# Attention with routed experts on one core: token biases in unit 5, Q rotated ahead of the reciprocals, two bank users moved to the ends of their units

## The diff under test

On ACT, `scaled` and `normed` of element `i + 3` move from unit 2 to units 6 and 7. On DVE, the token biases that they need move from unit 1 to unit 5, and the rotation of Q in unit 3 moves ahead of the reciprocal and the normalization. On TensorE, the second transposition of maxima (unit 1) goes behind the weighing of its unit, and the values (unit 2) go behind the weighing and the maxima. No operation is added or taken away.

```diff
 # ACT
-                    if u == 2 and has(i + 3):
-                        scaled(act, i + 3)
-                        normed(act, i + 3)
...
+                    if u == 6 and has(i + 3):
+                        scaled(act, i + 3)
+                    if u == 7 and has(i + 3):
+                        normed(act, i + 3)
 # TensorE
                     if has(i):
                         scores(pe, i, par, u)
-                    if u == 1 and has(i):
-                        turn_maxima(pe, i, par, 1)
-                    if u == 2 and has(i) and has(i + 1):
-                        values(pe, i + 1)
...
                         weigh(pe, i - 1, 1 - par, UNITS - 2 + u)
+                    if u == 1 and has(i):
+                        turn_maxima(pe, i, par, 1)
...
                         maxima(pe, i + 1, 1 - par, u - 2)
+                    if u == 2 and has(i) and has(i + 1):
+                        values(pe, i + 1)
 # DVE
-                    if u == 1 and has(i + 3):
+                    if u == 5 and has(i + 3):
                         token_biases(dve, i + 3)
...
                     if u == 3 and has(i) and has(i + 2):
                         latent_normed(dve, i + 2)
+                        rotate(dve, i + 2, MISC, q_pe, q_tmp, q_sum)
...
-                    if u == 3 and has(i) and has(i + 2):
-                        rotate(dve, i + 2, MISC, q_pe, q_tmp, q_sum)
```

## The computation

```python
x = x + _L0_xattn_ref(_layernorm(x), ctx, ctx, ...)     # not touched
y = rmsnorm(_layernorm(x), norm1_w)
q = (y @ Wq.T).reshape(b, t, 16, 8).transpose(0, 2, 1, 3)
latent = layernorm(y @ Wdkv.T, ln_g, ln_b)              # 64 features
k = (latent @ Wuk.T)...; v = (latent @ Wuv.T)...        # split like q
q, k = apply_rope(q), apply_rope(k)
scores = where(causal, q @ k.T / sqrt(8), -inf)
x1 = _layernorm(x) + (softmax(scores) @ v) @ Wo.T
x1 = x1 + moe(rmsnorm(x1, norm2_w), ...)                # best of four experts
out = x + x1
```

## Where the time went without the edit

| | us |
|---|---|
| median of 3 runs | 345.17 (342.58 to 345.6) |
| the profiled execution, its own time | 347.48 |
| its span | 345.5 |
| TensorE matmul busy in the span | 283.0 (82%) |
| TensorE weight loads busy | 200.5 (58%) |
| DVE busy | 209.2 (61%) |
| POOL busy | 165.0 (48%) |
| ACT busy | 122.0 (35%) |
| mean granted clock of TensorE | 0.911 of full speed |

### Profiler output for the unedited kernel

One profiled execution on the slowest core, in us unless ns is written; L12 is line 12 of the kernel. 1 busy time (PEld: TensorE's weight loads), 2 busy tenths in 40 slices (PEclk: granted clock), 3 DMA queues, 4 the chain that ended last, 5 costly groups with the idle time before them and its releaser, 6 DMA issues. The chain is left out here.

```text
span 345.5 us, 6512 instructions
## 1 busy us (share of the span) xinstructions
PE 283.0 (82%) x1896; PEld 200.5 (58%) x1912; DVE 209.2 (61%) x549; ACT 122.0 (35%) x290; POOL 165.0 (48%) x342
## 2 busy tenths in 40 slices
PE   1668967877998998898798798899999826888893
PEld 1423464523766666666566576667667612787882
DVE  3867543574565966974864964975837751355651
ACT  1022114234436437246237245335244310333330
POOL 8588323124335346248138327336274651166663
PEclk9999955765899999999899899999999978699997
DMA  8900030210011010011011011011000004223210
GB/s 263 384 21 1 12 98 0 61 40 25 0 38 26 4 47 13 14 44 40 11 36 47 4 37 56 3 43 49 0 26 9 32 30 116 82 81 88 84 41 17
DMA packets 19164, 17.50 MB, mean 51 GB/s; under 512 B 2736, under 2 KB 17072, under 8 KB 19008
## 3 DMA queue, kind: packets, MB, share of 16 engines
q1 hardware_dynamic: 15216, 8.84, 9.5%
q10 hardware_dynamic: 2544, 5.16, 4.3%
q0 software_dynamic: 1376, 3.16, 2.8%
HBM read 8.77 MB, written 4.29 MB: 38 GB/s over the span
## 5 line engine op out<-in xcount | busy, mean ns | idle before, releaser
L651 POOL TENSOR_SCALAR_AFFINE_SELECT arena<-arena 128x256 f32<-128x256 f32 x128 | 52.5, 435 | 101.3 <-ACT arena L530 101.2
L812 PE MATMUL PS<-arena,vst 128*128 128x256 f32 x256 | 83.0, 407 | 2.5 <-POOL arena L651 2.5
L530 ACT ACTIVATE arena<-PS 128x768 f32<-128x768 f32 x64 | 51.8, 810 | 59.6 <-PE PS L798 59.4
L1193 DVE TENSOR_REDUCE mx<-PS 128x4 f32<-128x1024 f32 (+1 forms) x48 | 58.6, 1222 | 23.5 <-PE PS L833 22.5
L814 PEld LDWEIGHTS PS<-arena,vst 128*128 128x128 f32 x256 | 50.4, 197 | 7.4
L814 PE MATMUL PS<-arena,vst 128*128 128x128 f32 x256 | 50.7, 281 | 0.0
L812 PEld LDWEIGHTS PS<-arena,vst 128*128 128x128 f32 x256 | 40.5, 197 | 10.0 <-issue 5.0
L1179 DVE RECIPROCAL iv<-avs 64x128 f32<-64x128 f32 x32 | 30.1, 944 | 16.0 <-ACT avs L549 14.3
L1106 PE MATMUL PS<-second,vst 128*128 x152 | 33.0, 306 | 0.7 <-ACT vst L598 0.7
L768 POOL DMA_INDIRECT out<-vst,where x19 | 18.8, 991 | 19.7 <-DVE vst L1463 13.3
L1106 PEld LDWEIGHTS PS<-second,vst 128*128 128x128 f32 x152 | 23.1, 196 | 1.0 <-issue 1.0
(11 more groups left out here) (197 smaller groups left out, 473.1 us busy)
## 6 DMA issues: line engine op xcount, KB each, us to landing
vst<-sorted_rows SPq DMA_DIRECT2D x19, 128.5 KB, 2.1
qs<-parts SPq DMA_DIRECT2D x64, 32.0 KB
ks<-parts SPq DMA_DIRECT2D x60, 32.0 KB
w<-pack ACTq DMA_DIRECT2D x1, 1040.5 KB, 9.5
X<-x SPq DMA_DIRECT2D x4, 256.0 KB, 8.7
second<-pack ACTq DMA_DIRECT2D x4, 256.0 KB, 10.3
w<-pack ACTq DMA_DIRECT2D x1, 674.0 KB, 7.3
sorted_rows<-blank SPq DMA_DIRECT2D x5, 128.5 KB, 5.7
```

Of the source, the lines that this page charges most:

```text
L530: act.activation(probs[:, u % RING, :].rearrange("p (j c) -> p j c", j=2), EX[u % 2], ACT.Exp, scale=SCALE).then_inc(exp_ok, 1)
L651: pool.affine_select(out=blocks, in_=blocks, compare_op=ALU.is_ge, fill=0.0, base=0, pattern=[[0, 2], [1, P]], channel_multiplier=-1).then ...
L812: pe.matmul(out, vst[:, par, 0, h, :], probs[:, u % RING, (T + P) * j:(T + P) * j + T], start=(h % 8 == 0), stop=False, skip_group_check=True)
L1193: dve.tensor_reduce(mx[:, par, of_tile, 2 * slot:2 * slot + 2 * heads].rearrange("p (m j) -> p m j", j=2), max_banks(b, v).rearrange("p j ...
```

## A guess before measuring

TensorE was taken to set the pace, with DVE, ACT and POOL in time. A naive 4.9 us was cut to 2 to 3 us, plus about 1.5 us from half clock: about 4 us, so 341.0 us, range 335.0 to 346.0.

## Timing with the edit

The edit cost 3.2% of the run time.

The changed kernel takes 355.36 us (median of 4 runs, 354.63 to 356.01), the kernel before beside it 345.38 us (342.58 to 347.97). The ratio is 1.0316, 95% interval 1.025 to 1.0382: slower by 3.2%, outside the range of the prediction (335.0 to 346.0 us). The ratio goes by the means of fast runs, so the kernel before's 347.97 us, over 1.5% above its fastest run, is not in it, and the quotient of the two medians is a little smaller.

What follows compares the result with a forecast made beforehand.

Steps and rivals of the forecast that it cites:

- The forecast gain of 4 us: Whole kernel: 2 to 3 us from earlier chain starts plus about 1.5 us from less half clock, together about 4 us.
- The wait for the rotation of Q goes.: TensorE, before turning the latents: most of the 6.0 us in five waits for Q's rotation should go.
- But a rotation moved inside DVE's chain does not shorten it.: DVE, gapless from biases (160.13) to row maximum's end (169.43): only an earlier start shortens it, so not all 4.9 us come.
- The values' wait (3.4 us) goes, the queries wait 0.3 us for the values' copy.: TensorE, values behind three more matmul groups: 3.4 us wait goes; queries, next bank user, wait about 0.3 us.
- The latents wait 0.6 us for the negation.: TensorE, latents directly after the late second maxima: a new wait of some 0.6 us for the negation.
- The copy of the sums ends near 160.0 us instead of 159.0 because ACT issues its row DMAs first.: ACT, 1.22 us of row DMAs before the weighted sums' copy: with the negation later, the copy ends near 160.0 us.
- it starts 0.3 us earlier in five or six elements: DVE's chain from biases to row maximum: starts about 0.3 us earlier, not 1.3, because the copy ends near 160.0 us.
- Five or six elements at 0.3 us give 2 to 3 us.: DVE's chain, summed over five or six elements: its earlier start gives 2 to 3 us.
- In the strongest case slower, 349 us, because the four scalings in ACT's last two units delay the exponentials.: ACT's last two units: scalings, some 1.7 us, delay exponentials, plus waits behind negation and values' copy: 349 us; slower, chance 0.10.
- The stretches at half clock shrink.: TensorE, two half-clock stretches, one of 3 us after a long wait: may shrink with that wait, another 1.5 us or so.

## Afterwards

### Why the prediction was wrong

The change made the kernel 3.2% slower, 355.36 us against 345.38 us, where 341.0 us was forecast. The main cause is one of its parts: turning (transposing) the second half of an element's row maxima, the second maxima, behind the weighing of unit 1. ACT negates those maxima and issues two row DMAs before it copies the weighted sums out of PSUM. So the copy came 1.0 us later in each of the seven elements that have one (3.9 to 4.0 us after the start of the exponential of unit 1, before 2.9 to 3.0), and both DVE's reciprocals and TensorE's next weighing waited for it. This part alone in the kernel before took 357.56 us; undone in the changed kernel it gave 346.87 us; and with all parts kept but the copy put ahead of the negation, 344.55 us.

The forecast gain of 4 us did not come either: with only the second maxima put back, all other parts of the change together left the time where it was (ratio 1.0005, interval 0.9964 to 1.0047).

Point by point:

- *The wait for the rotation of Q goes.* Right: 6.0 us in five waits are not there any more. *But a rotation moved inside DVE's chain does not shorten it.* The runs bear this out: with the second maxima back, TensorE waited 4.5 us for row maxima between 100 and 262 us, before 0.8 us, and that kernel was as fast as before, not faster.
- *The values' wait (3.4 us) goes, the queries wait 0.3 us for the values' copy.* Right: 2.1 us in six waits between 80 and 285 us. What it left out is that the values had filled the time before the weighing: in element 6 (counted from 0) TensorE stood 2.16 us there, before 0.73 us. With the values alone put back the kernel took 356.5 us, so this was not the cause by itself.
- *The latents wait 0.6 us for the negation.* Right: 3.3 us in six waits, and harmless: with the copy first this wait was longer (4.1 against 2.8 us between 100 and 262 us) and the kernel faster.
- *The copy of the sums ends near 160.0 us instead of 159.0 because ACT issues its row DMAs first.* Right: the copy came 1.0 us later. The prediction had the cause in hand and priced it wrongly.
- *DVE's chain (the reciprocals, then the row maxima that TensorE needs) was freed by the token biases only at 160.13 us, so with the copy at 160.0 it starts 0.3 us earlier in five or six elements.* This is the step that failed. In the element that was read it holds: counted from the exponential of unit 1, the first reciprocal started at 4.43 us before and 4.05 us after. But that element was one of two in which DVE was held by the token biases beyond the copy (the first reciprocal 1.42 and 1.29 us after the copy's end). In the other five the reciprocal followed the copy by 0.03 us: there the copy was what DVE waited for, and 1.0 us later copy was 1.0 us later chain. Of the 15.6 us before the biases, only 2.1 us lay behind the end of a copy. With the copy early but the first reciprocal held back to the changed kernel's place, the kernel took 349.48 us, against 344.55 us without that: about half of the loss.
- *Five or six elements at 0.3 us give 2 to 3 us.* They give 1.5 to 1.8 us. And an earlier start of the chain did not shorten an element as such: with the second maxima put back, the chain began 1.4 and 1.3 us earlier than before in the two elements where the biases had held it (3.0 us after the exponential instead of 4.4 and 4.3), and these took 24.9 and 27.5 us, against 25.0 and 27.4.
- The same step also left out TensorE. Its first weighing of an element overwrites the bank of the sums and waits for the copy. It followed the copy by 0.09 to 0.10 us in the last two elements of the kernel before, and in all seven of the changed one. The profile names POOL's mask as what ended this wait, but in the element read the mask ended at 164.07 us and the copy at 164.58. And where the values stay ahead of that weighing, TensorE waits for the latents' copy, which ACT makes right behind the copy of the sums (5.9 us between 100 and 262 us with the second maxima alone moved, 3.4 us before).
- *In the strongest case slower, 349 us, because the four scalings in ACT's last two units delay the exponentials.* The time was 6 us beyond that, and not for this reason: with the scalings in their new place and the copy first the kernel took 344.55 us.
- *The stretches at half clock shrink.* The one of element 3, behind the rotation's wait, went, and that element took 1.5 us less. But others came after the new waits: some 33 us at 1.2 GHz between 80 and 272 us, before some 16. These 17 us more at half clock are worth about 8.5 us at full clock, an estimate from the two levels, and TensorE's matmul busy time grew by 8.0 us. In the traces of the other slow kernels it was 32 us (second maxima alone moved) and 28 us (values put back), in those of the kernels as fast as before 16 to 22 us (22 with the second maxima back, 18 with the copy first, 17 with the row DMAs behind the copy). With the copy first and the reciprocals held back it was 15 us and the kernel still lost time, so DVE's part of the loss comes without it. The windows of the changed kernel behind the wait of element 6:

```profile
246.00:248.00 2.00, 2.00 (x12) 0.54 0.01 4
248.00:250.00 2.00, 2.00 (x11) 0.50 0.00 0
250.00:252.00 2.00, 2.00 (x7) 0.50 0.00 0
252.00:254.00 2.00, 2.00 (x15) 0.75 0.00 0
```

The columns are stretch, its us, TensorE's busy us, granted clock, DMA share and GB/s. The clock was full up to 246 us, the engine stood 2.16 us until 245.23, and the level is 1.2 GHz from about 246 to 253 us. Not every such wait was followed by this: after the one of 2.16 us in the next element, until 270.48, the clock stayed full up to 280 us. The Trainium skill, "TensorE: Matmul & The Clock Gate", section "What's actually happening", says that the gate follows how busy the engine has been recently; the trace agrees so far that the fall came behind the wait, at the end of 4 us (242 to 246 us) in which the engine worked 1.85 us.

Left open: the first element took 26.9 us instead of 23.7, with the half clock of the loop's start lasting until about 96 us instead of 89. It has no copy of sums. The traces with the second maxima back and with the row DMAs behind the copy have 26.9 us too, and these two kernels are as fast as the one before. With the copy first it was 23.6 us, though that kernel and the changed one have the same program up to the next element, so the order of the operations alone does not decide it. What does was not found. The other open end is how the loss divides between DVE's chain and TensorE's own waits with the half clock behind them: no run delayed the bank alone.

### What to carry to other kernels

Before an operation is moved because its consumer can wait, look at what stands behind that consumer in its engine's program. Here a negation that had time to spare stood ahead of a copy that two engines were waiting for, and dragged it along. Check in every period, not in one, which of two inputs came last: a long wait that ends in one event says nothing on how much later the other input may come. Where an engine has both DMAs to issue and a copy that frees a bank, try the copy first: here that took 1.4 to 1.9 us of delay from each of seven elements and undid the whole 3.2%.

### What the runs showed of the hardware

ACT did not run its next operation while it issued DMAs: two row DMAs ahead of the copy took 1.19 to 1.22 us, and the copy behind them, whose input was ready (162.0 against 163.98 us), started 0.1 us after their end. The Trainium skill, "Perfetto Trace Analysis", section "What 'DMA-bound' means", says that the window shown on the issuing engine's track is the making of descriptors and not the move of data. No run here parts these two. What the runs show is that the window holds ACT: with the same DMAs issued behind the copy, the copy ended 1.4 us earlier and the kernel took 344.12 us instead of 355.36.
